# Token weights and bias ahead of the patches, patch norms by square roots, head 0's projections in two pairs of row tiles

**Profiler page.** One profiled execution on the slowest core, in us unless ns is written; L12 is line 12 of the kernel. 1 busy time (PEld: TensorE's weight loads), 2 busy tenths in 40 slices (PEclk: granted clock), 3 DMA queues, 4 the chain that ended last, 5 costly groups with the idle time before them and its releaser, 6 DMA issues.

```text
span 269.9 us, 3828 instructions
## 1 busy us (share of the span) xinstructions
PE 260.3 (96%) x1438; PEld 221.2 (82%) x1438; DVE 156.7 (58%) x322; ACT 130.9 (49%) x222; POOL 0.2 (0%) x4
## 2 busy tenths in 40 slices
PE   7789999999999999999999999999999999999994
PEld 6434445999999999999999999999999999997673
DVE  5559978655635554554626355545446263758885
ACT  2643962446445353544454454535444545465580
POOL 0000000000000000000000000000000000000000
PEclk9999999999999999999999999999999999999888
DMA  6999000044031231404040413214040400000004
GB/s 177 335 275 379 6 0 1 2 155 155 12 146 35 120 106 50 155 0 155 0 155 0 155 21 135 91 64 155 0 155 0 155 0 0 0 1 2 0 0 136
DMA packets 5319, 23.57 MB, mean 87 GB/s; under 512 B 1005, under 2 KB 1469, under 8 KB 3136
## 3 DMA queue, kind: packets, MB, share of 16 engines
q1 hardware_dynamic: 5312, 23.48, 26.2%
HBM read 22.56 MB, written 0.92 MB: 87 GB/s over the span
## 4 chain that ended last, share of the span: by engine, by line
PE 89%; DMA 4%; DVE 3%; SPq 2%; issue 1%; ACT 1%; DVEq 0%
PE bank L286 15%; PE bank L287 15%; PE bank L288 15%; PE acc L423 9%; PE acc L321 9%; PE bank L399 5%; PE bank L407 5%; PE acc L427 4%; DMA tokw_raw<-tok_w 4%; PE acc L529 3%; PE bank L413 3%; PE bank L392 2%; SPq L238 2%; DVE stats L1016 1%; PE acc L489 1%; PE bank L515 1%
## 5 line engine op out<-in xcount | busy, mean ns | idle before, releaser
L286 PE MATMUL bank<-ht_hi,qkvw_hi 128*128 128x448 f32 (+2 forms) x204 | 74.9, 367 | 0.5 <-DVE ht_lo L783 0.5
L287 PE MATMUL bank<-ht_lo,qkvw_hi 128*128 128x448 f32 (+2 forms) x204 | 73.4, 360 | 0.0
L288 PE MATMUL bank<-ht_hi,qkvw_lo 128*128 128x448 f32 (+2 forms) x204 | 73.3, 360 | 0.0
L783 DVE TENSOR_TENSOR qkvw_lo<-raw,qkvw_hi 128x1536 fp32r<-128x1536 f32 x16 | 28.1, 1758 | 30.7 <-ACT qkvw_hi L561 30.7
L286 PEld LDWEIGHTS bank<-ht_hi,qkvw_hi 128*128 128x128 f32 x204 | 38.4, 188 | 3.6 <-issue 0.6
L288 PEld LDWEIGHTS bank<-ht_hi,qkvw_lo 128*128 128x128 f32 x204 | 38.4, 188 | 3.2
L287 PEld LDWEIGHTS bank<-ht_lo,qkvw_hi 128*128 128x128 f32 x204 | 38.5, 189 | 3.0
L783 DVE TENSOR_TENSOR z_lo<-bank,z_hi 128x448 fp32r<-128x448 f32 x15 | 9.4, 624 | 43.1 <-ACT z_hi L561 43.1
L321 PE MATMUL acc<-tokw_raw,xt 128*112 128x512 f32 x64 | 29.3, 598 | 2.5 <-DMA tokw_raw<-tok_w 2.5
L561 ACT CAST qkvw_hi<-raw 128x1536 fp32r<-128x1536 f32 x16 | 23.6, 1482 | 0.0
L321 PEld LDWEIGHTS acc<-tokw_raw,xt 128*112 128x112 f32 x64 | 10.6, 177 | 15.7 <-issue 9.6
(11 more groups left out here) (126 smaller groups left out, 349.6 us busy)
## 6 DMA issues: line engine op xcount, KB each, us to landing
raw<-heads_w SPq DMA_DIRECT2D x16, 1024.0 KB, 4.9
tokw_raw<-tok_w SPq DMA_DIRECT2D x4, 512.0 KB, 7.5
x_in<-patches SPq DMA_DIRECT2D x3, 448.0 KB, 9.5
ffnw_raw<-ffn_w SPq DMA_DIRECT2D x1, 1024.0 KB, 17.7
out<-h_sb SPq DMA_DIRECT2D x3, 224.0 KB, 2.6
x_in<-patches SPq DMA_DIRECT2D x2, 224.0 KB, 3.0
g_row<-tok_g SPq DMA_DIRECT2D x1, 224.0 KB, 11.0
b_row<-tok_b SPq DMA_DIRECT2D x1, 224.0 KB, 12.7
```

Source lines behind the costliest of these rows:

```text
L286: nc.tensor.matmul(ps, hi, whi, start=first, stop=False, skip_group_check=True)
L287: nc.tensor.matmul(ps, hi, wlo, start=False, stop=False, skip_group_check=True)
L288: return nc.tensor.matmul(ps, lo, whi, start=False, stop=last, skip_group_check=True)
L783: return nc.vector.tensor_tensor(dst, src, hi.bitcast(F32), ALU.subtract)
```

**Starting point.**

| what | before |
|---|---|
| time, median of 3 | 271.23 us |
| the profiled execution | 271.67 us |
| its span | 269.9 us |
| TensorE busy | 260.3 us (96%) |
| VectorE busy | 156.7 us (58%) |
| ScalarE busy | 130.9 us (49%) |
| share of TensorE in the chain that ended last | 89% |
| one piece of the token weights (4 in all) | 512 KB |
| one patch row tile (the first is in two halves of 224 KB) | 448 KB |
| token bias | 66 KB |

**Task.**

```python
# token embedding
x = layer_norm(patches, g1, b1)             # 448 rows x 1024
h = layer_norm(x @ W + b, g2, b2)           # 448 x 512
# attention, 16 heads, each sample's 7 rows see one another causally
n = layernorm(h)
q, k, v = n @ W_Q[i].T, n @ W_K[i].T, n @ W_V[i].T
h = h + sum_i softmax(mask(q @ k.T / sqrt(128))) @ v @ W_O[i].T
# feed-forward with x rounded to fp8 by one scale for the whole tensor
n = layernorm(h)
h = h + round_fp8(n / scale) @ (weight * weight_scale).T + bias
```

**Modification.** The queue issues the first two weight pieces and the bias ahead of row tile 1, and all four pieces ahead of row tile 2. Row tiles 1 to 3 and the first embedding norm join those that take a square root on ScalarE; `rsqrt_from_roots` handles several columns at once. Row tile 1's transposes move behind chunk 6 of tile 0's embedding. Two warm-up matmuls go. Head 0's projections run for row tiles 0 and 1 (224 columns), then for row tiles 2 and 3 (224 columns), the second part ordered so that the products with `ht_lo` come last. In the last stage ScalarE's `normed_evacuate(1)` moves behind the first two `take_quantum`.

```diff
--- before.py
+++ after.py
@@ -37,8 +37,8 @@
 LN_EPS, NORM_EPS = 1e-6, 1e-5
 
 
-ROOTS = {0: LN_EPS, 2 * TILES + 1: NORM_EPS, TILES + 2: LN_EPS, 2 * TILES + 2: NORM_EPS,
-         TILES + 3: LN_EPS, 2 * TILES + 3: NORM_EPS}
+ROOTS = {0: LN_EPS, 1: LN_EPS, 2: LN_EPS, 3: LN_EPS, TILES: LN_EPS, 2 * TILES + 1: NORM_EPS, TILES + 2: LN_EPS,
+         2 * TILES + 2: NORM_EPS, TILES + 3: LN_EPS, 2 * TILES + 3: NORM_EPS}
 FP8_MAX, SCALE_EPS = 448.0, 1e-7
 SHIFT_20 = 2.0 ** 20
 QUANTUM_MIN = 1.5 * 2.0 ** (20 - 6)
@@ -246,13 +246,13 @@
             load(ident_sb[:], ident, ident_landed)
             load(g1_col[:], tok_g1, cols_landed)
             load(b1_col[:], tok_b1, cols_landed)
+            load_tokw(0)
+            load(tok_b_raw[:], tok_b, tok_b_landed)
+            load_tokw(1)
             load(x_in[:, 1, :], patches[1], x_landed[1])
-            load_tokw(0)
-            load_tokw(1)
             load_tokw(2)
+            load_tokw(3)
             load(x_in[:, 2, :], patches[2], x_landed[2])
-            load_tokw(3)
-            load(tok_b_raw[:], tok_b, tok_b_landed)
             load(x_in[:, 3, :], patches[3], x_landed[3])
             load(g2_row[:], tok_g2.to_broadcast([TR, D]), rows_landed)
             load(b2_row[:], tok_b2.to_broadcast([TR, D]), rows_landed)
@@ -312,7 +312,7 @@
                     if k % 4 == 3:
                         mm.then_inc(xt_ps, 1)
 
-            def embed(t, half):
+            def embed(t, half, within=None):
                 for k in range(half * KIN // 2, (half + 1) * KIN // 2):
                     for i, (first_chunk, _) in enumerate(TOKW_PIECES):
                         if t == 0 and k == first_chunk:
@@ -320,6 +320,8 @@
                     pe.wait_ge(xt_ok, KIN * t + k + 1)
                     nc.tensor.matmul(acc[t][0:TR, :], xt[:, t % 2, k * TR:(k + 1) * TR], tokw_raw[:, k, :],
                                      start=(k == 0), stop=False, skip_group_check=True)
+                    if k == KIN - 2 and within is not None:
+                        within()
                 if half == 1:
                     if t == 0:
                         pe.wait_ge(tok_b_lo_ok, 1)
@@ -354,6 +356,9 @@
             patch_transposes(0)
             for t in range(TILES):
                 embed(t, 0)
+                if t == 0:
+                    embed(t, 1, within=lambda: patch_transposes(1))
+                    continue
                 if t + 1 < TILES:
                     patch_transposes(t + 1)
                 else:
@@ -365,7 +370,6 @@
             for c in range(TILES - 1):
                 for t in range(TILES - 1):
                     residual_transpose(c, t)
-            keep_warm(2, bank[2])
 
 
             def project(which, ps, s, done=None, rows=slice(0, ROWS), chunks=range(KD)):
@@ -442,21 +446,43 @@
 
             pe.wait_ge(qkvw_hi_ok, 1)
             pe.wait_ge(qkvw_lo_ok, 1)
-            pe.wait_ge(ht_hi_ok, 3)
-            pe.wait_ge(ht_lo_ok, 3)
-            first_part, last_part = slice(0, 3 * TR), slice(3 * TR, ROWS)
+            pe.wait_ge(ht_hi_ok, 2)
+            pe.wait_ge(ht_lo_ok, 2)
+            first_part, last_part = slice(0, 2 * TR), slice(2 * TR, ROWS)
             project(0, bank[0], 0, o_ps, rows=first_part)
             project(1, bank[1], 0, rows=first_part)
-            for t in range(TILES):
+            for t in range(TILES - 1):
                 residual_transpose(TILES - 1, t)
-            for c in range(TILES - 1):
+            project(2, bank[2], 0, rows=first_part, chunks=range(KD // 2))
+            stream_transposes(3)
+            project(2, bank[2], 0, rows=first_part, chunks=range(KD // 2, KD))
+            for c in range(TILES):
                 residual_transpose(c, TILES - 1)
-            stream_transposes(3)
-            project(2, bank[2], 0, rows=first_part)
+            def project_last(which, products, first=False, done=None):
+                for k in range(KD):
+                    wh, wl = qkvw_hi[0][:, which, k, :], qkvw_lo[0][:, which, k, :]
+                    hi, lo = ht_hi[:, k, last_part], ht_lo[:, k, last_part]
+                    for w, moving in products(wh, wl, hi, lo):
+                        last = nc.tensor.matmul(bank[which][:, last_part], w, moving,
+                                                start=first and k == 0 and w is wh, stop=done is not None and k == KD - 1,
+                                                skip_group_check=True)
+                if done is not None:
+                    last.then_inc(done, 1)
+
+            def high(wh, wl, hi, lo):
+                return (wh, hi), (wl, hi)
+
+            def low(wh, wl, hi, lo):
+                return ((wh, lo),)
+
             pe.wait_ge(ht_hi_ok, TILES)
+            project_last(0, high, first=True)
+            project_last(1, high, first=True)
             pe.wait_ge(ht_lo_ok, TILES)
-            for which, done in enumerate((q_ps, k_ps, v_ps)):
-                project(which, bank[which], 0, done, rows=last_part)
+            project_last(0, low, done=q_ps)
+            project_last(1, low, done=k_ps)
+            project_last(2, high, first=True)
+            project_last(2, low, done=v_ps)
             pe.wait_ge(q_ok, 1)
             scores(0)
             value_transposes(0)
@@ -572,8 +598,10 @@
                 nc.scalar.activation(x_in[:, t, c], x_in[:, t, c], ACT.Identity, bias=nmr[:, t:t + 1],
                                      scale=rstd[:, t:t + 1]).then_inc(x_normed, 1)
 
-            def patch_evacuate(t):
+            def patch_evacuate(t, between=None):
                 for half in range(2):
+                    if half == 1 and between is not None:
+                        between()
                     act.wait_ge(xt_ps, 2 * t + half + 1)
                     if t >= 2 and half == 0:
                         act.wait_ge(tok_ps, t - 1)
@@ -607,32 +635,35 @@
             normalise(0, slice(IN_DIM // 2, IN_DIM))
             act.wait_ge(cols_landed, 32)
             patch_evacuate(0)
-            normalise(1)
             act.wait_ge(tok_b_landed, 16)
             hi_part(tok_b_split[:], tok_b_raw[:]).then_inc(tok_b_hi_ok, 1)
-            patch_evacuate(1)
+            take_root(1)
+            normalise(1)
+            patch_evacuate(1, between=lambda: take_root(2))
             normalise(2)
+            take_root(3)
+            take_root(TILES)
             normalise(3)
             patch_evacuate(2)
             split_qkv(0, 0, 0)
             split_qkv(1, 0, 1)
             split_out(0, 0)
             normalise_stream(0)
+            take_root(2 * TILES + 1)
             patch_evacuate(3)
-            take_root(2 * TILES + 1)
             stream_evacuate(0)
+            take_root(TILES + 2)
             normalise_stream(1)
-            take_root(TILES + 2)
             stream_evacuate(1)
             take_root(2 * TILES + 2)
             normalise_stream(2)
             stream_evacuate(2)
             take_root(TILES + 3)
+            act.wait_ge(late_landed, 64)
+            hi_part(ffn_b_split[:], ffn_b_raw[:]).then_inc(ffn_b_hi_ok, 1)
             take_root(2 * TILES + 3)
             stream_evacuate(3)
 
-            act.wait_ge(late_landed, 64)
-            hi_part(ffn_b_split[:], ffn_b_raw[:]).then_inc(ffn_b_hi_ok, 1)
             nc.scalar.activation(root[:, 0:1], eps_4[:, 0:1], ACT.Exp)
 
             def exponentiate(h):
@@ -747,10 +778,10 @@
             scale_rows(0)
             scale_rows(1)
             scale_rows(2)
-            normed_evacuate(1)
             act.wait_ge(factor_20_ok, 1)
             take_quantum(0)
             take_quantum(1)
+            normed_evacuate(1)
             take_quantum(2)
             act.wait_ge(factor_ok, 1)
             scale_piece(2)
@@ -800,31 +831,37 @@
                 else:
                     need(step)
 
-            def rsqrt_from_root(c, between=None):
-
-
-                i = list(ROOTS).index(c)
-                v, y, n = vscaled[:, c:c + 1], rstd[:, c:c + 1], newton[:, c:c + 1]
-                minus_v4 = mark(nc.vector.tensor_scalar(v, moments[:, c, 1:2], ROOTS[c], -4.0,
-                                                        ALU.add, ALU.mult))
+            def rsqrt_from_roots(columns, between=None):
+                minus_v4, done = {}, {}
+                for c in columns:
+                    need_moments(c, None)
+                    minus_v4[c] = mark(nc.vector.tensor_scalar(vscaled[:, c:c + 1], moments[:, c, 1:2], ROOTS[c], -4.0,
+                                                               ALU.add, ALU.mult))
                 if between is not None:
                     between(0)
-                dve.wait_ge(root_ok, i + 1)
-                link(nc.vector.reciprocal(y, root[:, i:i + 1]))
+                for c in columns:
+                    i = list(ROOTS).index(c)
+                    dve.wait_ge(root_ok, i + 1)
+                    done[c] = mark(nc.vector.reciprocal(rstd[:, c:c + 1], root[:, i:i + 1]))
```

(27 more changed lines are left out.)

**Predicted.** The change was taken to act on the first 57 us, before a TensorE-bound loop that stays unchanged; 1.0 us (start) + 1.4 us (projections) = 2.4 us, to 268.8 us, range 267.8 to 270.3 us.

**Effect.** Change in run time: -0.59%.

The changed kernel takes 269.34 us (median of 11 runs, 268.02 to 270.42) against 271.09 us for the kernel before (11 runs, 269.55 to 271.76) on the same chip: ratio 0.9941, 95% interval 0.9918 to 0.9965, about 1.6 us less. Run again in a later comparison it took 268.58 us against 270.62 us: ratio 0.9929 (0.9907 to 0.9951). The gain is real and small.

What follows compares the result with a forecast made beforehand.

Steps and rivals of the forecast that it cites:

- Projections: Head 0's projections: 224-column matmuls cost the 0.114 us of 112 columns, 8.2 us against about 9.8 us; scores 1.4 us sooner.
- The cap on that gain: Before head 0's scores: last tile's norm chain still takes 6.2 us, so TensorE idles about 1 us before the last transposes.
- The rival of the forecast: Head 0's projections: 224 columns cost near 0.2 us each, pairs take 14.4 us, kernel 274.5 us; slower given 0.04.
- Start: First loads: last weight piece lands near 15.3 us instead of 16.84, tile 1's embedding starts about 1.0 us earlier, at 18.2.
- The square roots shorten waits off the path: Patch and first embedding norms: square roots only shorten waits off the path, with no term in the sum.
- The bias order: First loads: the bias moved earlier in the queue only shortens waits off the path, with no term in the sum.
- The place of the transposes: Tile 0's embedding: row tile 1's transposes come behind the last weight piece, costing 0.8 us that used to be over by then.

**Why the prediction was right, and where a step missed.**

Main cause. What the change gains is mostly head 0's projections in two pairs of row tiles: made alone on the kernel before (with the two warm-up matmuls dropped) they took the ratio to 0.9959 (0.9941 to 0.9976), 1.1 us of the 1.6 to 1.9 us that the whole change brings (ratios 0.9941 and 0.9929), and taken out of the changed kernel they lengthened the stretch from the last embedding to head 0's scores from 11.97 back to 13.25 us. The stretch is 13.25 us with the two warm-up matmuls and without them, so dropping those brought nothing.

Projections, forecast at 1.4 us: right in mechanism and nearly in size. The forecast said that 224 columns would cost what 112 cost. In the changed kernel 224-column matmuls start 0.11 us apart (36 of them in 4.03 us, 0.112 us each), as 112-column ones did before (0.114), while 336 columns took 0.157. The fourth row tile alone thus paid for its 112 columns what a pair pays for 224. The Trainium skill, "TensorE: Matmul & The Clock Gate", section "LDWEIGHTS (loading the stationary operand)", gives a weight load as its columns / 1.2 ns, which makes 107 ns for 128 columns, an estimate by that formula; the measured floor of 0.112 us lies just above it. No run here varied the weights, so that the floor is the weight load is argued and not shown, and the float32 transposes of the same trace, which load 128 columns each as well, go below the formula (8 in 0.77 us, 0.096 us each).

The cap on that gain, also forecast: the last row tile's norm chain does not shrink (43.92 to 50.14 us before, 42.05 to 48.28 us after, both 6.2 us), so of some 1.7 us saved in matmuls (72 at 0.112 us for 36 at 0.157 and 36 at 0.114) 1.28 us were left, and TensorE stood still for 1.25 us ahead of the last transposes. The forecast was 11.8 us from the last embedding to the scores, the trace has 11.97. The rival of the forecast, 224 columns at near 0.2 us each, is ruled out by the same rows. (Its 274.5 us was rough: 14.4 us in place of 8.2 on 268.8 is 275.0 us, and 274.0 us if the forecast 1 us of idling is filled.)

Start, forecast at 1.0 us: the term was probably too large, and it rested on a single landing. The step took one execution's landing of the last weight piece (16.84 us) and scaled it by the bytes ahead of it to 15.3 us. With the new order the piece landed at 13.65, 14.15, 15.90 and 15.98 us, the last two in kernels with the projections or the norms put back; with the old order at 14.63 us (pairs alone), 16.84 us (the kernel before) and 17.29 us (the changed kernel with the old order put back). The pace of the traces moves it by about 2.5 us, more than the order does. Tile 1's embedding started 1.88 us earlier in the profile of the changed kernel (17.27 us) than in that of the kernel before (19.15 us), and by the following estimate most of that is the pace of the two executions. Compared at like pace, as tile 1's start against the landing of the row `b2_row`, ahead of which both orders have the same loads, the order is worth about 0.55 us (an estimate from five traces). Together with 1.28 us from the projections that makes 1.8 us, which agrees with the 1.6 and 1.9 us timed. The timed runs do not settle the start: on top of the pairs it brought 0.75 us on one chip (268.53 against 269.28 us, means), but on another everything but the pairs was no faster than the kernel before, at a ratio of 1.0032 (0.9998 to 1.0065) in five runs. Its size, and even its sign, stay open.

"The square roots shorten waits off the path": wrong. With Newton steps put back for the patch norms the kernel took 270.30 us, ratio 0.9993 (0.9965 to 1.002), so without them the whole gain is gone. In that trace tile 1's embedding started 7.13 us after that tile's statistics, against 6.27 and 6.28 us in the two profiles of the changed kernel; row tile 3's scale was ready only at 26.7 us, tile 2's evacuation went behind it, and TensorE waited 0.66 us at 28.36 us. The forecast saw that the third tile's norm would be ready only just in time, but put the roots at nothing in its sum; it looked at waits in the old order, where patch tiles came early. Once the weights go first, the tile norms have no slack left: in the changed kernel's first profile the chain runs through row tile 1's landing, statistics, root and normalisation (11.00 to 15.08 us), and in its second, where it runs through the third weight piece (12.38 us), tile 1 was normalised only at 15.22 us for transposes that started at 15.28.

The bias order was put off the path too. With the pairs alone and the old order, in a quick execution, the last weight piece had landed at 14.63 us, the matmuls behind it take 1.97 us, and TensorE then had to wait until 16.84 us for the low part of the bias, some 0.2 us; in the changed kernel that part was ready at 14.46 us. The move in the last stage brought nothing: from head 0's scores to the end the changed kernel took 214.08 and 214.12 us in its two profiles, and the kernel with the pairs alone, which has the old last stage, 214.11 us.

The place of the transposes was costed rightly as a part of the sum (0.8 us behind the last piece), but it is also what makes the new order bearable. With them back in the middle the kernel took 274.04 us, ratio 1.0139 (1.0085 to 1.0193).

The total, forecast 268.8 us from 271.23, was close to the 269.34 and 268.58 us measured, with the start's term probably too large and the roots' part in it overlooked. As a gain it was further off, 2.4 us against 1.6 and 1.9, and part of the nearness is luck: the 271.23 us that it started from was the highest of the medians of the kernel before (271.09, 270.39 and 270.62 us in the later comparisons). The profiled pair's 3.6 us splits into 1.9 us of start, mostly pace by the estimate above, 1.3 us of projections and 0.4 us of last stage, where the granted clock was 0.80 in one execution and 1.00 in the other over the same eight microseconds.

**What to carry to other kernels.**

When a product must be cut so that part of it can start early, look in the trace for the width below which a narrower matmul costs no less (112 columns cost what 224 did here), and cut no piece narrower than that; two equal halves beat three quarters and a quarter here. A change of load order has to be judged with what waits for the loads that it delays: their norm and the place of their first use on TensorE moved with it, and without the quicker norm the kernel was no faster than before (ratio 0.9993), without the later transposes slower (1.0139). Where a stage waits on the first loads, one profile of each kernel is no comparison; set the events against a load that both versions have at the same place in the queue.

**What the runs showed of the hardware.**

Landing times of the same loads varied from trace to trace, over executions on more than one chip, far more than the kernel's time did elsewhere: VectorE's wait ahead of row tile 3's statistics, for loads with the same loads ahead of them, ended between 18.30 and 20.86 us in the five traces compared, while the stretch from head 0's scores to the end took 214.1 us (214.08 to 214.12) in five of the eight profiled executions. In the other three it took 214.5 to 214.6 us, and there the granted clock was about 0.8 in one of the two eight-microsecond windows from 250 to 266 us (0.80 in the kernel before).

With row tile 1's transposes back in the middle, TensorE stood still for 3.61 us (12.5 to 16.2 us). Its granted clock was 1.00 until 15 us and 0.50 from 15.5 to 21.5 us, though it worked without a gap from 16.2 us on; eight transposes took 1.75 us instead of 0.99 and eight matmuls 5.69 us instead of 3.60. In this case the wait's indirect cost, 0.8 and 2.1 us, was most of its direct one.
